# Moving the softmax maximum's subtraction from VectorE to TensorE, into the score bank

### What is the reference?

```python
def _L1_xattn_ref(x, cond, Wq, bq, Wk, bk, Wv, bv, Wo, bo):
    ...
    k = jnp.pad(k, ((0, 0), (0, 0), (pad_left, pad_right)))
    v = jnp.pad(v, ((0, 0), (0, 0), (pad_left, pad_right)))
    idx = jnp.arange(T)[:, None] + jnp.arange(W)[None, :]
    k_win = k[:, :, idx].reshape(B, H, hd, T, W)
    v_win = v[:, :, idx].reshape(B, H, hd, T, W)
    qh = q.reshape(B, H, hd, T)
    dots = jnp.einsum('bhdt,bhdtw->bhtw', qh, k_win) * scale
    attn = jax.nn.softmax(dots, axis=-1)
    out = jnp.einsum('bhtw,bhdtw->bhdt', attn, v_win)
...
x = x + jnp.tanh(g_xattn[0]) * _L0_xattn_ref(ctx_4096, ctx_4096, _layernorm(x, axis=-1))
x = x + jnp.tanh(g_ffn[0]) * _L0_ffn_ref(_layernorm(x, axis=-1), ...)
x = x + jnp.tanh(g_xattn[1]) * _L1_xattn_ref(_layernorm(x, axis=-1), ctx_4096, ...)
x = x + jnp.tanh(g_ffn[1]) * _L1_ffn_ref(_layernorm(x, axis=-1), ...)
```

### What was edited?

The maximum is now stored negated, in bf16 (`ntop`), and VectorE no longer subtracts. TensorE adds the negated maximum to the bank itself, by four matmuls with 32 columns of the identity each (`shift`), and ScalarE reads the bank for the exponential. `shift(s)` stands at the start of TensorE's step `s`, ahead of `scores(s + 1)`; in step 0 it stands behind `scores(1)`. The mask is also put in by four matmuls of 32 columns in place of one of 128. The score bank of a block is now free for the next but one only when the exponential is done.

```diff
--- before.py
+++ after.py
@@ -268,8 +268,7 @@
             xn2 = sb("xn2", [P, D])
             qsb = sb("qsb", [P, D])
             kz = sb("kz", [P, HEADS, UP])
-            top = [sb(f"top{p}", [P, HEADS]) for p in range(2)]
-            shifted = [sb(f"shifted{p}", [P, HEADS, SPAN]) for p in range(2)]
+            ntop = [sb(f"ntop{p}", [P, HEADS], BF16) for p in range(2)]
             probsT = [sb(f"probsT{p}", [P, HEADS, 2, SUB]) for p in range(2)]
             spare = sb("spare", [P, 1])
             rden = sb("rden", [P, 2, 4])
@@ -287,7 +286,7 @@
                 xb_ready xs_ready scale_ready xs_rounded qx_ready qT_done qT_copied gate_done up_done gact_ready
                 gu_read tanh_done xsi_scale xsi_rounded qi_ready qiT_done qiT_copied y_done x2_ready
                 xn2_ready q_done q_copied k_done k_copied kz0_ready kz1_ready v_done v_copied vT_done vbd_ready s_done
-                shifted_ready probs_ready probsT_ready pv_done pv_read oc_ready o_done x3_ready x3_stored
+                top_ready shift_done probs_ready probsT_ready pv_done pv_read oc_ready o_done x3_ready x3_stored
                 inter_ready prod_ready silu_ready rden_ready y_read order_d
                 order_a order_b order_c order_ma order_mb order_mc""".split()
             S = {n: sem(n) for n in names}
@@ -481,10 +480,11 @@
                                 .then_inc(S["v_copied"], 1)
                         if C:
                             n = c * NB + s
-                            act.wait_ge(S["shifted_ready"], n + 1)
+                            act.wait_ge(S["shift_done"], n + 1)
                             if positive(n - 1):
                                 act.wait_ge(S["probsT_ready"], n - 1)
-                            act.activation(probs[s % 2][:, :, 0:SPAN], shifted[s % 2][:], ACT.Exp) \
+                            act.activation(probs[s % 2][:, :, 0:SPAN],
+                                           sbank[:, s % 2, 0:HEADS * SPAN].rearrange("p (h w) -> p h w", h=HEADS), ACT.Exp) \
                                 .then_inc(S["probs_ready"], 1)
                         if A and s == 0:
                             act.wait_ge(S["ctxT_done"], a + 1)
@@ -550,7 +550,7 @@
 
             @block.vector
             def _(dve):
-                oa, ob, od, oc_ = (Order(S[f"order_{g}"]) for g in "abdc")
+                oa, ob, od = (Order(S[f"order_{g}"]) for g in "abd")
                 om = [Order(S[f"order_m{g}"]) for g in "abc"]
 
                 def moments(src, tile, n, g):
@@ -572,7 +572,7 @@
 
                 def step(i, p, turn):
                     (a, b, d, c, e), (A, B, DD, C, E) = tiles_of(i)
-                    for order, t in ((oa, a), (ob, b), (od, d), (oc_, c)):
+                    for order, t in ((oa, a), (ob, b), (od, d)):
                         order.tile(t)
                     if B:
                         dve.wait_ge(S["rstd_b"], b + 1)
@@ -592,19 +592,14 @@
 
                             dve.wait_ge(S["s_done"], n + 1)
                             sj = sbank[:, s % 2, 0:HEADS * SPAN].rearrange("p (h w) -> p h w", h=HEADS)
-                            dve.tensor_reduce(top[s % 2][:], sj, AX.X, ALU.max).then_inc(oc_.sem, oc_.up())
+                            if positive(n - 1):
+                                dve.wait_ge(S["shift_done"], n - 1)
+                            dve.tensor_reduce(ntop[s % 2][:], sj, AX.X, ALU.max, negate=True).then_inc(S["top_ready"], 1)
                         if normal:
                             dve.wait_ge(S["rden_ready"], nn + 1)
                             dve.tensor_tensor(pvn[:].rearrange("p s q d -> p q s d"), pv[:, :, :, 0:HD],
                                               rden[:].unsqueeze(3).broadcast_to([P, 2, 4, HD]), ALU.mult) \
                                 .then_inc(S["pv_read"], 1)
-                        if C:
-                            dve.wait_ge(oc_.sem, oc_.count())
-                            if positive(n - 1):
-                                dve.wait_ge(S["probs_ready"], n - 1)
-                            dve.tensor_tensor(shifted[s % 2][:], sj,
-                                              top[s % 2][:].unsqueeze(2).broadcast_to([P, HEADS, SPAN]), ALU.subtract) \
-                                .then_inc(S["shifted_ready"], 1)
                         if normal:
                             dve.wait_ge(S["pv_read"], nn + 1)
                             if jn == 0 and positive(tn - 1):
@@ -742,14 +737,25 @@
                     if j == 4:
                         pe.wait_ge(S["kz1_ready"], HEADS * (c + 1))
                     if positive(n - 1):
-                        pe.wait_ge(S["shifted_ready"], n - 1)
-                    pe.matmul(sbank[:, j % 2, 0:HEADS * SPAN], identb[:], band[:].rearrange("p h w -> p (h w)"),
-                              start=True, stop=False, skip_group_check=True)
+                        pe.wait_ge(S["probs_ready"], n - 1)
+                    for u in range(4):
+                        pe.matmul(sbank[SUB * u:SUB * u + SUB, j % 2, 0:HEADS * SPAN], identb[:, SUB * u:SUB * u + SUB],
+                                  band[:].rearrange("p h w -> p (h w)"), start=True, stop=False, skip_group_check=True)
                     for u in range(4):
                         t0 = P * j + SUB * u
                         ins = pe.matmul(sbank[SUB * u:SUB * u + SUB, j % 2, 0:HEADS * SPAN], qsb[:, t0:t0 + SUB],
-                                        kz[:, :, t0:t0 + SPAN], start=False, stop=True, skip_group_check=True)
+                                        kz[:, :, t0:t0 + SPAN], start=False, stop=False, skip_group_check=True)
                     ins.then_inc(S["s_done"], 1)
+
+                def shift(j, c):
+
+                    n = c * NB + j
+                    pe.wait_ge(S["top_ready"], n + 1)
+                    for u in range(4):
+                        ins = pe.matmul(sbank[SUB * u:SUB * u + SUB, j % 2, 0:HEADS * SPAN], identb[:, SUB * u:SUB * u + SUB],
+                                        ntop[j % 2][:].unsqueeze(2).broadcast_to([P, HEADS, SPAN]), start=False, stop=True,
+                                        skip_group_check=True)
+                    ins.then_inc(S["shift_done"], 1)
 
                 def step(i, p, turn):
                     (a, b, d, c, e), (A, B, DD, C, E) = tiles_of(i)
@@ -759,6 +765,8 @@
                     for s in range(NB):
 
 
+                        if C and s:
+                            shift(s, c)
                         if C and 0 < s < NB - 1:
                             scores(s + 1, c)
                         t, j, on = block_at(s, 1, c, e, C, E)
@@ -785,6 +793,7 @@
                         if C and s == 0:
                             scores(0, c)
                             scores(1, c)
+                            shift(0, c)
                         if A and s == 0:
                             pe.wait_ge(S[f"ctxa_in{p}"], 16 * (turn + 1))
                             if C:
```

### Where does the old version spend its time?

How to read it: one execution, slowest core, us unless ns; L and a number is a source line. 1 busy time by engine, 2 the same in 40 slices (tenths; PEclk the granted TensorE clock), 3 DMA queues, 4 the chain that set the end, 5 groups by cost and what they waited for, 6 DMA issues and landing times.

```text
span 1710.3 us, 31730 instructions
## 1 busy us (share of the span) xinstructions
PE 1523.0 (89%) x12113; PEld 761.4 (45%) x12240; DVE 919.2 (54%) x1868; ACT 780.5 (46%) x1743; POOL 430.5 (25%) x523
## 2 busy tenths in 40 slices
PE   6568888887888888886899999999999999999997
PEld 3334444343434443333344444444444444444443
DVE  2368888787878888676653333322333233333332
ACT  1448888787878887775621121112111121112110
POOL 1165555555555555332210000000000000000000
PEclk9889999999999999897999999999999999999999
DMA  9211111111111100205810000000000000000000
GB/s 350 83 53 39 51 51 51 51 51 51 51 51 51 50 26 27 87 26 186 282 51 25 1 25 25 25 7 18 25 25 25 0 25 25 25 0 25 25 13 13
DMA packets 30553, 88.32 MB, mean 52 GB/s; under 512 B 4592, under 2 KB 5360, under 8 KB 30448
## 3 DMA queue, kind: packets, MB, share of 16 engines
q1 hardware_dynamic: 22672, 65.12, 10.9%
q10 hardware_dynamic: 7776, 21.70, 3.3%
HBM read 67.93 MB, written 18.87 MB: 51 GB/s over the span
## 4 chain that ended last, share of the span: by engine, by line
PE 47%; issue 4%; DVE 1%; DMA 1%; ACT 1%; POOL 0%; POOLq 0%; ACTq 0%; DVEq 0%
PE yb L1284 22%; PE ub L1257 22%; PE tb L1269 2%; PE xbank L1232 1%; PE lb L1296 0%; DMA x_tiles<-in_up_w 0%; DMA inv_up_or_beta<-in_up_w 0%; DMA xT<-in_up_w 0%; DVE up_lo L1156 0%; DVE expert_lo L1156 0%; DVE xT L1143 0%; DVE st L1116 0%; DVE down_lo L1156 0%; ACT up_hi L1068 0%; DVE rw L1171 0%
## 5 line engine op out<-in xcount | busy, mean ns | idle before, releaser
L473 ACT ACTIVATE vbd<-tbank 32x128 f32<-32x128 f32 x1024 | 274.0, 268 | 63.0 <-PE tbank L778 40.1
L1257 PE MATMUL ub<-up_hi,xT 128*128 128x512 bf16 x1008 | 238.9, 380 | 4.3 <-issue 3.5
L1284 PE MATMUL yb<-down_hi,hT 128*128 128x512 bf16 x1006 | 236.6, 380 | 5.5 <-issue 4.7
L1149 DVE COPY hT<-tb 128x1024 bf16<-128x1024 bf16 x80 | 55.3, 691 | 288.5 <-PE tb L1269 288.5
L373 POOL TENSOR_SCALAR kz<-kp,headmask 128x528 f32<-128x528 f32 (+1 forms) x256 | 193.9, 777 | 0.0
L1088 ACT ACTIVATE rl<-ub 128x512 f32<-128x512 f32 x64 | 38.1, 596 | 301.5 <-PE ub L1257 301.5
L1049 POOL TENSOR_TENSOR st<-st,neg_half 128x1 f32<-128x1 f32 x16 | 23.4, 1460 | 586.9 <-DVE st L1121 586.9
L1083 ACT ACTIVATE hf<-ub,rw 128x512 f32<-128x512 f32 x16 | 11.0, 687 | 339.5 <-DVE rw L1171 339.5
L1257 PEld LDWEIGHTS ub<-up_hi,xT 128*128 128x128 bf16 x1024 | 98.8, 98 | 117.7 <-issue 4.6
L1284 PEld LDWEIGHTS yb<-down_hi,hT 128*128 128x128 bf16 x1024 | 98.1, 98 | 114.5 <-issue 5.3
L1257 PE MATMUL ub<-up_lo,xT 128*128 128x512 bf16 x512 | 122.2, 382 | 0.0
(11 more groups left out here) (206 smaller groups left out, 2516.2 us busy)
## 6 DMA issues: line engine op xcount, KB each, us to landing
x_tiles<-in_x SPq DMA_DIRECT2D x16, 512.0 KB, 4.4
ctxa<-in_ctx SPq DMA_DIRECT2D x16, 512.0 KB, 5.3
ctxc<-in_ctx SPq DMA_DIRECT2D x16, 512.0 KB, 3.5
x_scratch<-x3o ACTq DMA_DIRECT2D x16, 512.0 KB, 2.8
x_tiles<-x_scratch SPq DMA_DIRECT2D x16, 512.0 KB, 3.3
out<-x_tiles ACTq DMA_DIRECT2D x16, 512.0 KB, 2.7
fc<-in_fc_w SPq DMA_DIRECT2D x1, 2048.0 KB, 15.2
stage<-in_gate_t SPq DMA_DIRECT2D x1, 2048.0 KB, 24.0
```

The source lines that it names most:

```text
L473: act.activation(vbd[j % 2][k][r, u, :, 0:HD], vwin[r, P * k:P * k + P].rearrange("p (h d) -> p h d", d=HD), ACT.Copy).then_inc(S["vbd_rea ...
L1149: dve.tensor_copy(hT[q][:].rearrange("p a k n -> p (a k n)"), tb[:, q, :]).then_inc(S["hT_copied"], 1)
L1257: ins = pe.matmul(ub[:, (ch + p) % 2, :], xT[p][xa][:, k, :], w[wa][:, k, c0:c0 + HALF], start=(q == 0 and k == 0), stop=(q == 2 and k == ...
L1284: ins = pe.matmul(yb[:, HALF * h:HALF * h + HALF], hT[(ch + p) % 2][:, xa, k, :], w[wa][:, k0 + k, HALF * h:HALF * h + HALF], start=(ch == ...
```

### What were the times without the change?

| what | value |
|---|---|
| median of three runs | 1716.29 us |
| the profiled execution, its span | 1710.3 us |
| TensorE matmuls busy | 1523.0 us (89%) |
| VectorE busy | 919.2 us (54%) |
| ScalarE busy | 780.5 us (46%) |
| GpSimd busy | 430.5 us (25%) |
| stretch 181 to 222 us (first stage): PE, DVE, ACT busy | 35.80, 35.41, 36.33 of 41 us |
| stretch 800 to 1710 us (second MLP): PE, DVE, ACT busy | 882.40, 324.38, 186.07 of 910 us |

### Did it help?

New time over old: 1.0924, so slower.

The changed kernel takes 1873.66 us (median of four runs, 1872.51 to 1877.42) against 1716.68 us before: ratio 1.0924, 95% interval 1.0901 to 1.0946, slower by 157 us. The prediction said 1845 us in a range of 1785 to 1890. (The ratios are those on record with the runs; they differ from the quotient of the two medians by 0.0014 at most.)

A forecast was written before the change was run, and what follows sets the result against it. No single engine paces the first stage; a closed ring of TensorE and ScalarE with little slack does. Stalls of 5.25 + 2.4 + 0.4 = 8 us per tile, 129 us over 16 tiles, gave 1845 us, range 1785 to 1890.

The forecast's parts named there:

- the added matmuls cost little: TensorE, first stage: four narrow shift matmuls run side by side, roughly 0.25 us per block; the mask costs what it did.
- VectorE's saved 0.54 us per block brings nothing: VectorE, first stage: subtraction removed, 69 us over 128 blocks; little lies on the path, as VectorE idles in most steps.
- The stall of 0.8 us in steps 3 to 7: Head of TensorE's step: shift waits 0.8 us for VectorE's maximum; with the shift, each step grows by about 1.05 us.
- Step 1, forecast at 2.4 us: TensorE waits 3.2 us for a maximum behind VectorE's MLP scale work; about 2.4 us remain after waits already there.
- its 0.4: First stage, steps 0 and 2 of a tile: together they add perhaps 0.4 us.
- The sum: First stage: 5.25 + 2.4 + 0.4 = 8 us per tile, 129 us over 16 tiles; last stage untouched.

### Why was the prediction right in direction and main mechanism, and 29 us short?

The main cause of the 157 us is where the shift stands in TensorE's fixed order: at the head of a step, in front of the next block's scores and the V transposes, so that TensorE stands still until VectorE has taken a maximum that stands, in VectorE's own fixed order, behind a reciprocal of the previous P·V product. With the same instructions and only the shift moved behind the scores and the V transposes the kernel took 1779.14 us in place of 1873.66: 94.5 of the 157 us. The second cause is the score bank, which is held until ScalarE's exponential has read it: TensorE waited 26.1 us for it in the changed kernel, 54.6 us once the shift stood later.

- **That the added matmuls cost little** held. The kernel before with its mask put in by twice four narrow matmuls, the same TensorE work as the change, took 1710.45 us against 1712.66. The forecast of 0.25 us per block was too high: the shift starts the mask 0.17 us later, and the narrow mask saves about 0.1 us before the scores. The 0.07 us that remain per block would be 9 us; none of them shows in the measured time, and why was not looked into.
- **That VectorE's saved 0.54 us per block brings nothing** held as far as it shows: VectorE still has idle time, 2.43 us before the reciprocal in the step read.
- **The stall of 0.8 us in steps 3 to 7** was read rightly from the trace before: 0.85 us in step 5 after. The forecast was that these five steps grow by 5.25 us in all; they grew by 1.10 + 0.77 + 0.92 + 0.91 + 1.16 = 4.86 us (mean of nine tiles). Its reason is shown: with the maximum taken ahead of the reciprocal, TensorE's order untouched, steps 5 and 6 fell to their old length and the kernel to 1831.84 us.
- **Step 1, forecast at 2.4 us**, grew by 2.56 us. The late maximum was read rightly (2.56 us of stall in the tile read); the clock fell besides in some tiles.
- **Step 2 is the step that failed.** The prediction gave 0.4 us to steps 0 and 2 together; step 2 alone grew by 2.88 us, 46 us over 16 tiles. The prediction gave no reason for its 0.4, and it did not price the line of the diff by which a score bank is free only after the exponential. ScalarE runs block 1's exponential behind two other copies; TensorE waited 1.52 us for it before the scores, and after that the sixteen matmuls of the step took 3.28 us in place of 1.95 (2.91 on average over twelve tiles). With the exponential alone moved ahead of those copies the kernel took 1824.84 us.
- **The sum**: 8 us per tile were forecast, 10.3 measured. 16 times the difference of 2.3 would be 37 us; the miss is 29, as tiles at the stage's end grew by less (the stretch from step 3 of the last tile but one to step 3 of the last by 7.2 us). The 0.4 us too much in steps 3 to 7 hid a part of step 2's miss.

The two causes are not simply additive. Shift late and exponential ahead in all steps took 1775.95 us, since the exponential then holds up the V copies that TensorE waits for. With the exponential ahead in step 1 alone, and step 1's shift behind the input's transposes too, the kernel took 1737.16 us. So 136.5 of the 157 us came back by order alone. About 24 us (ratio 1.0132) stay: step 7 is 1.0 us longer than before and step 2 0.8, while steps 1 and 4 are 0.5 and 0.6 shorter. In step 2 the clock has a part: its sixteen matmuls took 2.52 us on average over twelve tiles against 1.95 before, 2.05 in tiles where the granted clock was 1.00 and 2.91 in one where it was 0.63. How the rest divides between the maximum's path across two engines, the clock and the read from the bank was not separated.

The Trainium skill, in "TensorE: Matmul & The Clock Gate", section "Architectural detail: the array is 16× 32×32, not 1× 128×128", says that ScalarE and VectorE take their instructions strictly in order. By that rule a maximum whose data have long been there still stands behind the reciprocal, and the trace agrees: 2.43 us idle, then reciprocal and maximum in 0.71 us.

### What carries over to other kernels?

When a step of an engine is given an operand that another engine makes, look at three places before the busy times: what stands in front of the producer in its own queue, what stands behind the consumer in its queue, and who holds the buffer in between for longer than before. Here the added matmuls alone cost nothing measurable, while moving the same instructions to other places in the queues brought the ratio from 1.092 to 1.013. Put the consumer behind work that is ready, and the read that frees a shared bank ahead of work that can wait, but together with the late consumer only in the step where that bank is waited for: ahead of the copies in every step it made a new wait for them.

### What did the runs show of the hardware?

TensorE's granted clock fell behind the stalls, and this was not in the forecast. Busy time of each engine in two stretches of the kernel after (behind a stretch's bounds stands its length, then PE, PEld, DVE, ACT and POOL, each with its instructions, then the granted clock, DMA share and GB/s):

```profile
331.50:336.00 4.50, 4.45 (x58) 3.16 (x58) 4.40 (x5) 1.31 (x3) 3.02 (x2) 0.63 0.11 41
340.00:344.00 4.00, 4.00 (x51) 3.88 (x52) 1.17 (x5) 2.97 (x10) 0.00 (x0) 0.64 0.00 0
```

Both lie behind a wait of TensorE (2.56 us, and 0.87 and 1.52 us), and the means of 0.63 and 0.64 say that most of each ran at 1.2 and the rest at 2.4 GHz. From 344 to 365 us the clock was 1.00, with step 5's stall of 0.85 us in it. The eight transposes took 1.91 us in the first stretch and the sixteen matmuls 3.28 in the second, against these in the same steps of the kernel before:

```profile
335.12 1.04 PE L727 MATMUL big<-ident,xn 128*128 128x128 f32 x8
...
340.70 1.95 PE L810 MATMUL big<-ctxT,xnT 128*128 128x128 f32 x16
```

The tile shown is one of the slower ones: over the last twelve tiles that have them the sixteen matmuls took 2.26 to 3.62 us after, 2.91 on average, and 1.95 in every one before. Over the first stage the granted clock was 0.97 before and 0.91 after. The stalls of steps 1 and 2 thus cost more than their length here.

Four narrow matmuls of 376 bf16 columns ran side by side in 0.35 us, about what one wide one took (0.33). Behind the wide mask the narrow score matmuls started 0.26 us later, behind the narrow mask 0.16 us. The Trainium skill, in "TensorEngine Tiling (Array Packing)", section "Key Properties", says that changing the tiling mode drains the engine; the 0.10 us agree with it.

The exponential took 484 ns from the bank and 516 ns from SBUF before (128x376, f32).

VectorE's rounding of `xsi` (128x512 to bf16) took 0.38 us in a tile before where GpSimd was idle, and 2.33 us after, where it ran beside GpSimd's 128x1024 product (below). In the two traces it took 0.38 to 0.43 us in the ten executions with next to no GpSimd work beside them, and 0.54 to 2.38 us in the other 22:

```profile
332.39 2.13 POOL L385 TENSOR_TENSOR xsu<-xb,inv_up_or_beta 128x1024 f32<-128x1024 bf16 x1
332.48 2.33 DVE L639 TENSOR_SCALAR qi<-xsi 128x512 bf16<-128x512 f32 x1
```

Its sum over the 16 tiles rose from 14.9 to 26.3 us, which eats part of what the removed subtraction freed. No run tells what this cost in time.
